# Edge softmax over sorted edges: the maximum of each 128-edge unit's own segments in place of a running maximum

## What was changed

There is no running maximum. The scores of two steps are transposed together, and two scans, one forward and one backward, give each edge the maximum of its own node within its own unit of 128 edges. Subtracted and transposed back, these scores feed the exponent. A node whose edges lie within one unit is summed in its accumulator row as before, with no factor. Where a node continues from the unit before, its part goes to one of four extra rows (124 to 127), so a window holds 124 nodes; there are 51 windows and 391 + 51 = 442 steps. After each step the four extra rows are stored to memory. A new stage, between the edges and the nodes, takes the first and last maximum of every unit (1,768 units, 3,536 values, in four partitions, one for each head), finds each crossing node's common maximum by scans, weights the stored parts and adds them to the accumulators in 64 chunks. The one-hot of the queries is built by VectorE, in one operation from the 16-bit node numbers. Six buffers instead of four hold gathered rows. The schedule computes the row of each edge from its node, its unit and the node of the edge ahead of the unit; all other stages go by tiles of 124 nodes.

```diff
+R = P - G
+NT = -(-N // R)
+TAIL = N - (NT - 1) * R
+NTE = NT + 1
...
-NS = NG + NT - 1
+NS = NG + NT
+NP = NS // 2
+assert NS % 2 == 0
 W = D + 1
-U = 4
+U = 6
...
+NE = G * NS
+ET = -(-NE // P)
+LASTE = NE - (ET - 1) * P
+CS = ET + NT - 1
...
+        merge_phase(nc, T)
...
+            link(nc.vector.tensor_scalar(place[:, :, :], dst_f[:, :, :], 0.5, 1.0 / R, ALU.add, ALU.mult))
+            link(nc.vector.tensor_scalar(place[:, :, :], place[:, :, :], 0.5, ROUND, ALU.subtract, ALU.add))
+            link(nc.vector.tensor_scalar(place[:, :, :], place[:, :, :], ROUND, None, ALU.subtract))
+            link(nc.vector.scalar_tensor_tensor(code[:, :, :], place[:, :, :], float(P - R), dst_f[:, :, :], ALU.mult, ALU.add))
+            nc.vector.tensor_copy(dst_s[:, :, :], code[:, :, :]).then_inc(shorts_set, 1)
...
+            link(nc.vector.scalar_tensor_tensor(place[:, :, :], place[:, :, :], float(R), dst_f[:, :, :], ALU.mult, ALU.subtract))
+            link(nc.vector.tensor_tensor(dst_f[:, :, :], dst_f[:, :, :], bcast(before[:, :].unsqueeze(2), 2, P), ALU.is_equal))
+            link(nc.vector.scalar_tensor_tensor(place[:, :, :], place[:, :, :], unit[:, 0:1], dst_f[:, :, :], ALU.add, ALU.mult))
+            nc.vector.tensor_tensor(code[:, :, :], code[:, :, :], place[:, :, :], ALU.add).then_inc(codes_set, 1)
...
+                if within(i, 4, NP + 4):
+                    for h in range(2):
+                        s = 2 * (i - 4) + h
+                        window = load(sp, c.nt_row, s)
+                        sp.wait_ge(acc_ready, s + 1)
+                        sp.dma_start(T.part_tab[bass.ds(s * G, G), :], accF[R:P, bass.ds(window, 1), :].rearrange("p a f -> p (a f)")).then_inc(part_out[h], 16)
...
+            def build_hot_w(s, u, turn4, h):
+                v.wait_ge(nodes_in[u % NN], 16 * (turn4 + 1))
+                wait(v, qe_ready, s - 1)
+                nc.vector.tensor_scalar(hot_w[:, h, :], nodes[:, u % NN, :], c.win_nodes[:, bass.ds(s, 1)], None, ALU.is_equal).then_inc(hot_w_ready, 1)
...
+            def body(i, m, k):
+                b, b1 = m % 2, (m - 1) % 2
+                fresh, new, old = within(i, 1, NP + 1), within(i, 0, NP), within(i, 2, NP + 2)
+                if fresh:
+                    v.wait_ge(scoreT_ready, i)
+                    v.wait_ge(flags_in[(m - 1) % NF], 32 * (2 * k + (m - 1) // NF + 1))
+                    nc.vector.tensor_tensor_scan(ahead[:, :], flags[:, (m - 1) % NF, 0:P], scoreT, -BIG, ALU.add, ALU.max).then_inc(ahead_ready, 1)
+                if within(i, 0, NP - 1):
+                    build_hot_w(2 * i + 2, 2 * m + 2, 3 * k + (m + 1) // 2, 0)
+                if fresh:
+                    v.wait_ge(ahead_ready, i)
+                    wait(v, kept, i - 2)
+                    nc.vector.tensor_tensor_scan(peak[:, b1, ::-1], flags[:, (m - 1) % NF, P:0:-1], ahead[:, ::-1], -BIG, ALU.add, ALU.max).then_inc(peak_ready, 1)
+                if old:
+                    accumulate_even(i)
+                if fresh:
+                    v.wait_ge(peak_ready, i)
+                    wait(v, shiftT_ready, i - 1)
+                    nc.vector.tensor_tensor(shift[:, :], scoreT, peak[:, b1, :], ALU.subtract).then_inc(shift_ready, 1)
+                if new:
+                    multiply(2 * i, 2 * m, 2 * k + m // 3, 0)
+                    add_up(2 * i, b, 0)
+                if fresh:
+                    build_hot_e(2 * i - 2, 2 * m - 2, 0, b1)
+                if new:
+                    multiply(2 * i + 1, 2 * m + 1, 2 * k + m // 3, 1)
+                if old:
+                    accumulate_odd(i)
+                if within(i, 0, NP - 1):
+                    build_hot_w(2 * i + 3, 2 * m + 3, 3 * k + (m + 1) // 2, 1)
+                if new:
+                    add_up(2 * i + 1, b, 1)
+                if fresh:
+                    build_hot_e(2 * i - 1, 2 * m - 1, 1, b1)
+            def accumulate_even(i):
+                window = load(v, c.nt_row, 2 * i - 4)
+                a = accF[:, bass.ds(window, 1), :].rearrange("p a f -> p (a f)")
+                v.wait_ge(sums_ready, 2 * i - 3)
+                wait(v, part_out[1], 16 * (i - 2))
+                nc.vector.scalar_tensor_tensor(a, a, c.in_rows[:, 0:1], sums[0], ALU.mult, ALU.add).then_inc(acc_ready, 1)
...
+            def body(i, m, k):
+                b1 = (m - 1) % 2
+                fresh, new = within(i, 1, NP + 1), within(i, 0, NP)
+                if fresh:
+                    act.wait_ge(shiftT_ready, i)
+                    wait(act, sums_ready, 2 * i - 4)
+                    nc.scalar.activation(pv[:, 2 * b1:2 * b1 + 2, :, :, D:W].rearrange("p u g h w -> p (u g h w)"), shiftT, ACT.Exp).then_inc(p_ready, 1)
+                    act.wait_ge(p_ready, i)
+                    products(2 * i - 2, 2 * m - 2, 2 * b1)
+                if new:
+                    localize(i, m, k, 0)
+                    localize(i, m, k, 1)
+                if fresh:
+                    nc.scalar.copy(c.peaks[:, bass.ds(i - 1, 1), :].rearrange("p a e -> p (a e)"), peak[:, b1, 0:P:P - 1])
+                    nc.scalar.copy(c.codes[:, bass.ds(i - 1, 1), :].rearrange("p a e -> p (a e)"), codeT[:, 0:P:P - 1]).then_inc(kept, 1)
+                    products(2 * i - 1, 2 * m - 1, 2 * b1 + 1)
...
+            def body(i, m, k):
+                b1 = (m - 1) % 2
+                fresh, new, old = within(i, 1, NP + 1), within(i, 0, NP), within(i, 2, NP + 2)
+                if fresh:
+                    pe.wait_ge(score_ready, 2 * i)
+                    pe.wait_ge(local_ready, 2 * i)
+                    wait(pe, shift_ready, i - 1)
+                    wait(pe, kept, i - 1)
+                    pe.sem_inc(turn_begins, 1)
+                    nc.tensor.transpose(bothT, score[:, b1, :], c.ident[:, :]).then_inc(scoreT_ready, 1)
+                if new:
+                    queries(2 * i + 1, 1)
+                if fresh:
+                    pe.wait_ge(shift_ready, i)
+                    wait(pe, p_ready, i - 1)
+                    pe.sem_inc(turn_begins, 1)
+                    nc.tensor.transpose(shiftT, shift[:, :], c.ident[0:SC, 0:SC]).then_inc(shiftT_ready, 1)
+                if within(i, 0, NP - 1):
+                    queries(2 * i + 2, 0)
+                if old:
+                    sum_up(2 * i - 3, 2 * m - 3, 2 * (m % 2) + 1, 1)
+                if fresh:
+                    sum_up(2 * i - 2, 2 * m - 2, 2 * b1, 0)
...
+def merge_phase(nc, T):
...
+            link(nc.vector.tensor_scalar(far, first_code, float(R), P - 1.0, ALU.max, ALU.min))
+            link(nc.vector.tensor_tensor(far, far, first_code, ALU.not_equal))
+            link(nc.vector.scalar_tensor_tensor(first, far, -BIG, first, ALU.mult, ALU.add))
+            link(nc.vector.tensor_scalar(far, last_code, float(R), P - 1.0, ALU.max, ALU.min))
+            link(nc.vector.tensor_tensor(far, far, last_code, ALU.not_equal))
+            link(nc.vector.tensor_scalar(fresh[:, 1:2 * NE:2], far, -BIG, None, ALU.mult))
+            link(nc.vector.tensor_scalar(far, last_code, 0.0, R - 1.0, ALU.max, ALU.min))
+            link(nc.vector.tensor_tensor(far, far, last_code, ALU.not_equal))
+            link(nc.vector.scalar_tensor_tensor(last, far, -BIG, last, ALU.mult, ALU.add))
+            link(nc.vector.tensor_tensor_scan(ahead, fresh[:, 0:2 * NE], flat, -BIG, ALU.add, ALU.max))
+            link(nc.vector.scalar_tensor_tensor(node, far, -BIG, last_code, ALU.mult, ALU.add))
+            link(nc.vector.tensor_tensor_scan(most[:, ::-1], fresh[:, 2 * NE:0:-1], ahead[:, ::-1], -BIG, ALU.add, ALU.max))
+            link(nc.vector.tensor_tensor(flat, flat, most, ALU.subtract))
+            v.sem_inc(falls_ready, 1)
+            link(nc.vector.tensor_tensor(node.rearrange("p (s g) -> p s g", g=G), node.rearrange("p (s g) -> p s g", g=G),
+                                         bcast(c.win_base[0:H, :].unsqueeze(2), 2, G), ALU.subtract))
+            link(nc.vector.tensor_tensor_scan(begun[:, 1:NE + 1], none, node, -BIG, ALU.add, ALU.max))
...
+            link(nc.vector.tensor_tensor(parts.rearrange("p t (h w) -> p t h w", w=W), parts.rearrange("p t (h w) -> p t h w", w=W),
+                                         bcast(entry[:, :, 0:H].unsqueeze(3), 3, W), ALU.mult))
+            v.sem_inc(weighted, 1)
+            v.wait_ge(rows_ready, 1)
+            def merge(i):
+                window = load(v, win_row, i, NT - 1)
+                a4 = acc4[:, bass.ds(window, 1), :, :].rearrange("p a h w -> p (a h) w")
+                a = accF[:, bass.ds(window, 1), :].rearrange("p a f -> p (a f)")
+                v.wait_ge(sums_ready, i + 1)
+                wait(v, merged, i)
+                nc.vector.tensor_tensor(a4, a4, bcast(rise[i % 2].unsqueeze(2), 2, W), ALU.mult).then_inc(scaled, 1)
+                v.wait_ge(scaled, i + 1)
+                nc.vector.tensor_tensor(a, a, sums[i % 2], ALU.add).then_inc(merged, 1)
+            for i in range(CS):
```

(144 more changed lines are left out.)

624 lines of the change are left out of this document (310 added, 314 removed).

## The computation

```python
e = jnp.einsum('ehd,ehd->eh', k[src], q[dst]) / jnp.sqrt(jnp.float32(H * D))
emax = jax.ops.segment_max(e, dst, num_segments=N)
ex = jnp.exp(e - emax[dst])
denom = jax.ops.segment_sum(ex, dst, num_segments=N)
a = ex / denom[dst]
m = v[src] * a[..., None]
ft2 = jax.ops.segment_sum(m, dst, num_segments=N).reshape(N, F)
```

## Where the time went without the edit

| what | before |
| --- | --- |
| time, median of 3 (least to most) | 3422.76 (3408.81 to 3423.15) |
| the profiled execution: time, span | 3419.38, 3417.3 |
| from one scan of the edge stage to the next (1499.98 to 1505.76 to 1511.58) | 5.78, 5.82 |
| busy of 700 us (1000 to 1700): TensorE, VectorE, ScalarE, GpSimd | 694.19, 628.91, 629.13, 467.14 |
| VectorE in a step: product, reduction, one-hot of the sums, scan (mean) | 1.221, 1.211, 0.654, 0.408 |
| VectorE: one of the four accumulator adds, 65 columns (mean ns) | 276 |
| ScalarE in a step: eight of the sixteen products; the two passes of its one-hot | 2.01; 0.71 and 0.61 |
| TensorE in the feature stage, one tile of nodes (from 65.68 to 68.48) | 2.80 |
| granted clock of TensorE, 1000 to 1700 | 0.99 |

### Its profile

One profiled execution on the slowest core, in us unless ns is written; L12 is line 12 of the kernel. 1 busy time (PEld: TensorE's weight loads), 2 busy tenths in 40 slices (PEclk: granted clock), 3 DMA queues, 4 the chain that ended last, 5 costly groups with the idle time before them and its releaser, 6 DMA issues. The chain is left out here.

```text
span 3417.3 us, 82119 instructions
## 1 busy us (share of the span) xinstructions
PE 3168.0 (93%) x18201; PEld 2612.5 (76%) x18202; DVE 2868.9 (84%) x9107; ACT 2695.0 (79%) x9968; POOL 1863.4 (55%) x1865
## 2 busy tenths in 40 slices
PE   4989999999999999999999999999999995899970
PEld 2658888888888888888888888888888874788860
DVE  5349899989999898998989899988999885789965
ACT  1349999988999899998989899988999883577750
POOL 0046666666666666666666666666666650500006
PEclk8989999999999999999999999999999997999985
DMA  6356666767666666767667676667666655711112
GB/s 192 139 164 202 203 206 203 201 197 203 203 204 206 186 205 201 206 200 205 200 200 205 198 205 202 205 199 202 200 203 206 197 171 133 114 47 47 45 34 76
DMA packets 365336, 599.33 MB, mean 175 GB/s; under 512 B 130218, under 2 KB 244648, under 8 KB 365128
## 3 DMA queue, kind: packets, MB, share of 16 engines
q0 software_dynamic: 144400, 467.07, 45.7%
q1 hardware_dynamic: 214588, 125.52, 14.3%
q10 hardware_dynamic: 6316, 6.40, 0.5%
HBM read 556.37 MB, written 42.42 MB: 175 GB/s over the span
## 5 line engine op out<-in xcount | busy, mean ns | idle before, releaser
L531 POOL DMA_INDIRECT arena<-kv_tab,arena x1756 | 1742.4, 992 | 869.2 <-issue 551.5
L637 ACT ACTIVATE arena<-arena 128x64 f32<-128x64 f32 x7024 | 1768.0, 335 | 0.0
L661 PE MATMUL psum<-arena 128*128 128x260 f32 x3512 | 1061.4, 411 | 0.0
L651 PE MATMUL psum<-arena 128*128 x3512 | 878.7, 393 | 10.5 <-ACT arena L620 10.5
L651 PEld LDWEIGHTS psum<-arena 128*128 128x128 f32 x3512 | 636.2, 191 | 86.5 <-issue 12.1
L552 DVE TENSOR_TENSOR arena<-arena,psum 128x1024 f32<-128x1024 f32 x439 | 536.1, 1221 | 127.2 <-DMA arena<-kv_tab,arena 118.2
L661 PEld LDWEIGHTS psum<-arena 128*128 128x128 f32 x3512 | 571.0, 192 | 67.3 <-issue 1.2
L592 DVE TENSOR_REDUCE arena<-arena 128x16 f32<-128x1024 f32 x439 | 532.0, 1212 | 0.0
L681 PEld LDWEIGHTS psum<-arena 128*128 128x128 f32 x3512 | 439.2, 192 | 103.5 <-DVE arena L588 78.7
L561 DVE SCALAR_TENSOR_TENSOR arena<-arena,psum 128x65 f32 x1756 | 483.9, 276 | 4.8 <-PE psum L661 4.6
L673 PEld LDWEIGHTS psum<-arena 128*128 128x128 f32 x3512 | 461.4, 192 | 31.1 <-DVE arena L547 1.4
(11 more groups left out here) (141 smaller groups left out, 2822.2 us busy)
## 6 DMA issues: line engine op xcount, KB each, us to landing
arena<-dst_pad SPq DMA_DIRECT2D x439, 128.0 KB
arena<-kv_tab,arena POOLq DMA_INDIRECT x1756
kv_tab<-arena SPq DMA_DIRECT2D x49, 256.0 KB, 2.0
arena<-meta_tab SPq DMA_DIRECT2D x439, 6.0 KB
arena<-flag_tab SPq DMA_DIRECT2D x439, 8.0 KB
xt_tab<-arena SPq DMA_DIRECT2D x1, 6370.0 KB, 26.1
xt_tab<-arena SPq DMA_DIRECT2D x49, 130.0 KB, 1.9
h_tab<-arena SPq DMA_DIRECT2D x49, 128.0 KB, 1.8
```

The lines of the kernel that those rows point to most:

```text
L531: pool.indirect_dma_start(out=kv[:, u, g, :], out_offset=None, in_=T.kv_tab[:, :], in_offset=bass.IndirectOffsetOnAxis(ap=meta[:, u, g:g + ...
L637: m = nc.scalar.activation(pv[:, u, g, h, 0:D], kv[:, u, g, F + h * D:F + (h + 1) * D], ACT.Copy, scale=pv[:, u, g, h, D:W])
L651: m = nc.tensor.matmul(qe[u % 2][:, g, :], hot_w[:, u, g * P:(g + 1) * P], qw, start=True, stop=True)
L661: m = nc.tensor.matmul(sums[su % 2], hot_e[:, su, g, :], pv[:, su, g, :, :].rearrange("p h w -> p (h w)"), start=(g == 0), stop=(g == G - 1))
```

## Expected

The edge step's bound moves from TensorE to GpSimd's gathers, saving 261 us; merge and longer stages give back 215, net about 46 less, friction takes 15 back: 3390 us, range 3320 to 3490.

## Measured

The edit cost 17.0% of the run time.

The kernel got slower: 3996.06 us (median; 3991.06 to 4008.12) against 3417.78 for the kernel before in the same comparison, a ratio of 1.170 with a 95% interval of 1.166 to 1.174. The profiled execution's span is 3998.1 us against 3417.3.

A forecast was written before the change was run, and what follows sets the result against it.

The forecast's parts named there:

- TensorE bounds the step before, and falls to about 4.1 us: Edge stage: TensorE, busy 694 of 700 us, loses the matmuls for maxima and reference, about 2 us a step.
- The limit moves to GpSimd's gathers, 5.17 us: Edge stage: four gathers a step, mean 991 ns with 0.30 us between them, become the limit at 5.17 us.
- VectorE's added one-hot: Edge stage: VectorE builds the window's one-hot in ScalarE's place; feared to slow the gathers, giving about 3520 us; slower 0.29.
- the other side: Edge stage: slowed gathers or waits between engines hold the step at 5.5 us, about 3520 us; slower 0.29.
- 15 us of friction: Edge steps: some friction takes back 15 us of the net gain of about 46 us.
- The saving, 261 us: Edge stage: 442 steps of 5.17 us, 2285 us, against 439 of 5.80, 2546 us.
- Schedule, features and nodes by the count of tiles: Stages around the edges: longer schedule adds about 11 us, two more tiles add 6 in features, 15 in nodes.
- Nodes and output, +18: Stages after the merge: two more tiles add 15 us in the node stage, the output 3.
- The merge, 180: New serial stage: chain about 50 us, picks, transposes and barriers 30, 64 chunks of about 1.6 us 100.

## Looking back

### Why the prediction was wrong

The prediction was 3390 us, 33 less than before; measured were 3996, 578 more. **The main cause is the order of one DMA queue: the store of the four extra rows stands behind the loads of two steps, and VectorE's next add waits for it. That order costs 438 us: with the store of a step issued behind one step's loads, and nothing left out, the kernel took 3558.27 us. The second cause is the tile of 124 rows: a transfer of 124 rows ran on about a quarter of the DMA engines, and with the main ones cut into 112 and 12 rows, and the queue left as it was, the kernel took 3805.05 us, 191 less.** With both mended, the order of the queue and the cut, it took 3381.93 us, 1.4% less than the kernel before (a ratio of 0.986, 0.983 to 0.989). So the new arithmetic does save a little time, and two costs of its transfers hid it.

The terms, as forecast and as measured (us):

| term | forecast | after | both mended |
| --- | --- | --- | --- |
| edge step | 5.17 | 6.09 | 5.13 |
| edge stage against before | −261 | +69 | −359 |
| merge | +180 | +232 | +232 |
| schedule | +11 | +63 | +13 |
| features | +6 | +67 | +7 |
| nodes and output | +18 | +149 | +71 |

- *TensorE bounds the step before, and falls to about 4.1 us.* Right. It was busy 694 of 700 us before; with the queue mended alone it was busy 570 of 700 at 4.99 us a step, 4.1 a step. VectorE and ScalarE came to 4.3 a step each, with 4.6 and 4.5 forecast.
- *The limit moves to GpSimd's gathers, 5.17 us.* Right as a limit, wrong as the step's time. With the queue mended the gathers' idle time was nearly all the 0.30 us ahead of each (156.6 of 170.0 us in 700), and the edge stage took 5.10 us a step; with the stores and their waits removed, and so without the parts of crossing nodes, it took 5.20. In the changed kernel GpSimd waited 115.4 us in 700 for ScalarE; with the queue mended, 5.8. VectorE's added one-hot, which the prediction feared, did not slow the gathers: 987 ns in the mean against 991 before.
- *The failed step: the engines' sums were taken for the step's time.* The prediction named waits that hold the step at 5.5 us as the other side, and put 15 us of friction into its sum, but looked for no chain of waits; the step became 6.09. The chain was in the diff: the second add waits for the landing of the first step's store, and the queue issues this store after the loads of both steps and the second store only after the second add. The trace has the loop: second add to its store 0.77, that store and six loads 8.87, the first store to the next second add 2.51, 12.15 us for two steps. No engine is full in it. With three loads between one store and the next, in place of six and none, the first store lands while the loads of the second step are issued: the queue waited 1.0 us in 700 for the add, not 110.9, and two steps took 9.98 us.
- *The saving, 261 us, was too small, not too large.* 439 steps of 5.80 are 2546 us, but the stage before took 2624.3 from start to end, so there was more to save: mended, it fell by 359.
- *Schedule, features and nodes by the count of tiles.* This is the second failed step: the tiles were counted (51 for 49), not their shape. While the features are loaded the DMA engines' mean share was 1.08 before (345 GB/s) and 0.25 after (78 GB/s). Loads of 123, 122, 120 and 112 rows, one after the other, gave shares of 0.19, 0.14, 0.87 and 0.83: the number of engines goes by the divisors of the row count, and 124 leaves four of sixteen. The Trainium skill, "DMA: Bandwidth & Descriptors", section "Why a DMA increments its semaphore by 16 and not by 1", states this rule: a DMA uses the largest number of engines up to 16 that divides the slowest dimension of both sides. The trace agrees for 124, 123, 122 and 120 rows (0.25, 0.19, 0.14, 0.87). With the transfers cut, the schedule and the features came out 13 and 6 us longer than before, near the 11 and 6 that the count of tiles had given.
- *Nodes and output, +18.* Of the measured 149, 110 are one wait: a load of h (the features after the first layer norm and ReLU) that stands behind a store of 6,423 KB of zeros, 120.78 us against 10.68, while the DMA share was 0.24. Cutting the store of zeros left 32.6 us of it in the kernel with both mends; the loads of h were not cut. The gathers of 124 rows in the output stage took 1497 ns in the mean against 1239 of 128 rows, and with both mends VectorE waited 57.9 us for them, against 39.8 before. Together these two waits grew by 40 of the 71 us that stay; the rest was not taken apart.
- *The merge, 180.* Right in kind, 52 us too small. The chain on four partitions took 43 (50 forecast) and the picks, transposes and barriers 38 (30). The 64 chunks took 152, not 100: four operations of 0.23, 0.42, 0.42 and 0.42 us are 1.5, but each chunk has two gaps, of 0.35 and 0.40 us, put down to issue, and takes 2.32. Both gaps stand where the program loads a register, the number of the tile and that of the window; that these loads cause them is read from the place, not tried.

That the predicted 3390 lies near the 3381.93 of the mended kernel is partly chance: by the table, a saving 98 us larger meets costs larger by about 108.

What stays open: with the queue mended, one pair of steps takes SyncE's queue almost all of its 9.98 us (it waited only 13 us in 700), so GpSimd's gathers and this queue both look close to the limit there, and no run tells how far either could go alone. Nor does any tell why the gathers took 978 ns in the mean in the kernel without the stores, which ran 3594.51 us, and 957 in the one with the queue mended, which ran 3558.27.

### What to carry to other kernels

Where a change adds a transfer that an engine must see land before its next use, write down the loop (engine, queue position of the transfer, everything ahead of it in that queue, landing, engine) and sum it; the busy sums of the engines don't contain it. When a change alters the number of rows of a tile, look at the divisors of the new number before counting tiles: 124 rows moved at 78 GB/s, and cut into 112 and 12 rows at 249. A row of waits in which an engine waits for a DMA and the queue of that DMA waits for the same line of the engine is the mark of such a loop.

### What the runs showed of the hardware

- A load of 120 rows ran at a DMA share of 0.87 and one of 122 rows at 0.14; two rows more took the load from 8.7 us, issue to issue, to 28.2.
- The three loads and one small store of a step take SyncE's queue close to 5 us, though the four issues themselves show as 0.34 to 0.79 us each. The longest gaps, about 1.2 us ahead of the first load and 1.4 to 1.5 ahead of the store, stand where the program loads a register; that this load causes them was not tried.
- In the merge a scan took about twice an elementwise operation of two tensors of the same length: 3.83 us against 1.99 for 1,768 columns, and 7.51 against 3.83 for 3,536.
- TensorE's granted clock was 0.92 in the edge stage (1000 to 1700) with its idle gaps and 1.00 with the queue mended, though TensorE was busy only 570 of 700 us there; in the merge, with short matmuls between VectorE's operations, it was 0.50, the 1.2 GHz level.
